# Queries and keys as two fp32r parts, and two heads in the two row halves of the TensorE array

**Profiler page.** How to read it: one execution, slowest core, us unless ns; L and a number is a source line. 1 busy time by engine, 2 the same in 40 slices (tenths; PEclk the granted TensorE clock), 3 DMA queues, 4 the chain that set the end, 5 groups by cost and what they waited for, 6 DMA issues and landing times.

```text
span 1353.4 us, 27550 instructions
## 1 busy us (share of the span) xinstructions
PE 1166.7 (86%) x8368; PEld 856.6 (63%) x8368; DVE 869.7 (64%) x2662; ACT 734.3 (54%) x1502; POOL 552.8 (41%) x611
## 2 busy tenths in 40 slices
PE   1233799999999899899999799899998899999997
PEld 1222686576667786576667686566666786676666
DVE  6897497575744497575744497575833587575733
ACT  1222346666674446666674446666673446666673
POOL 4353254434243263434243263434343364434333
PEclk9555899999999999999999999999999999999999
DMA  8344621322011621312011611312011611312011
GB/s 178 111 156 147 200 63 49 92 60 56 25 41 49 183 53 49 92 59 56 25 41 49 186 49 51 100 49 56 25 41 49 201 35 56 95 48 56 25 41 63
DMA packets 87222, 103.42 MB, mean 76 GB/s; under 512 B 13088, under 2 KB 75040, under 8 KB 87072
## 3 DMA queue, kind: packets, MB, share of 16 engines
q1 hardware_dynamic: 72352, 86.86, 22.0%
q10 hardware_dynamic: 14720, 14.68, 3.6%
HBM read 52.89 MB, written 48.24 MB: 75 GB/s over the span
## 4 chain that ended last, share of the span: by engine, by line
PE 56%; issue 14%; DVE 8%; DMA 6%; ACT 2%; POOL 2%; SPq 1%; DVEq 0%; ACTq 0%; POOLq 0%
PE bank L885 17%; PE bank L953 10%; PE bank L939 9%; PE bank L986 9%; PE bank L920 8%; DMA QS<-qk_parts 3%; PE bank L905 2%; DMA QS<-MT 2%; DVE MX L797 1%; DVE A L845 1%; DVE A L856 1%; DVE MX L800 1%; PE bank L912 1%; PE bank L929 1%; POOL A L688 1%
## 5 line engine op out<-in xcount | busy, mean ns | idle before, releaser
L729 ACT ACTIVATE PR<-bank 128x512 f32<-128x512 f32 (+3 forms) x768 | 357.0, 493 | 275.1 <-PE bank L939 270.6
L800 DVE CUSTOM_DVE_ANT_0 junk<-bank,causal 128x128 bf16<-128x128 f32 (+3 forms) x512 | 244.4, 485 | 95.9 <-issue 90.8
L688 POOL TENSOR_TENSOR A<-A,U 128x512 f32<-128x512 f32 x128 | 163.9, 1280 | 337.6 <-DVE A L856 337.6
L920 PE MATMUL bank<-KS,QS 96*128 96x512 bf16 (+3 forms) x768 | 240.2, 336 | 37.1 <-DMA QS<-qk_parts 19.7
L986 PE MATMUL bank<-WD,HI 128*128 128x256 f32 x1024 | 251.2, 312 | 15.9 <-POOL LO L692 15.9
L939 PE MATMUL bank<-QS,KS 99*128 99x512 bf16 (+3 forms) x768 | 242.1, 336 | 8.8 <-DMA QS<-MT 4.6
L885 PE MATMUL bank<-xT,WU 128*128 128x256 f32 x1536 | 247.5, 300 | 0.0
L885 PE MATMUL bank<-xT,WG 128*128 128x256 f32 x1536 | 244.5, 299 | 0.0
L885 PEld LDWEIGHTS bank<-xT,WG 128*128 128x128 f32 x1536 | 205.6, 190 | 24.6 <-issue 18.9
L797 DVE TENSOR_REDUCE MX<-bank 128x1 f32<-128x512 f32 x256 | 176.0, 688 | 69.1 <-PE bank L920 68.0
L885 PEld LDWEIGHTS bank<-xT,WU 128*128 128x128 f32 x1536 | 207.2, 191 | 20.7 <-issue 10.7
(11 more groups left out here) (86 smaller groups left out, 1275.8 us busy)
## 6 DMA issues: line engine op xcount, KB each, us to landing
KS<-qk_parts SPq DMA_DIRECT2D x32, 384.0 KB, 6.4
QS<-qk_parts SPq DMA_DIRECT2D x32, 384.0 KB, 7.2
xn_parts<-XS SPq DMA_DIRECT2D x20, 512.0 KB, 5.6
xT<-xn_parts ACTq DMA_DIRECT2D x20, 512.0 KB, 3.9
head_outputs<-OD SPq DMA_DIRECT2D x32, 256.0 KB, 2.1
qk_parts<-PR SPq DMA_DIRECT2D x16, 384.0 KB, 2.6
qk_parts<-PT SPq DMA_DIRECT2D x16, 384.0 KB, 2.6
X<-in_L_attn_encodings SPq DMA_DIRECT2D x4, 1024.0 KB, 17.4
```

The lines of the kernel that those rows point to most:

```text
L688: nc.gpsimd.tensor_tensor(A[:, i % 2, :], A[:, i % 2, :], U[:], ALU.mult).then_inc(product, 1)
L729: nc.scalar.activation(PR[:, t % 2, h, 0:512 - off], wbank[use % 2][:, 0:512 - off], ACT.Exp, scale=0.25).then_inc(w_free, 1)
L800: nc.vector.tensor_tensor_reduce(out=junk[:, use % 2, 0:w], in0=bank[:, 0:w], in1=causal[:, 512 - w:], scale=1.0, scalar=LOWEST, op0=ALU.a ...
L920: last = nc.tensor.matmul(dst[:, 0:k1 - k0], QS[0:KS_ROWS, g % 2, h, qb * P:(qb + 1) * P], KS[0:KS_ROWS, g % 2, h, k0:k1], start=True, sto ...
```

**Old kernel.**

| | before |
|---|---|
| median of three runs | 1358.56 us (1357.2 to 1360.56) |
| span of the profiled execution | 1353.4 us |
| TensorE busy | 1166.7 us, 86% |
| TensorE weight loads | 856.6 us, 63% |
| VectorE busy | 869.7 us, 64% |
| ScalarE busy | 734.3 us, 54% |
| GpSimd busy | 552.8 us, 41% |
| chain that ended last | TensorE 56%, issue 14%, VectorE 8%, DMA 6% |

**Computes.**

```python
xn = _layernorm(x, axis=-1)
# attention
qkv = xn @ w_attn + b_attn
q, k, v = jnp.split(qkv, 3, axis=-1)           # each to (B, 16 heads, S, 16)
scores = jnp.einsum('bhqd,bhkd->bhqk', q, k) / jnp.sqrt(16.)
scores = jnp.where(causal, scores, NEG_INF)
attn = jnp.einsum('bhqk,bhkd->bhqd', softmax(scores), v) @ w_proj + b_proj
# FFN
gate, up = xn @ Wg.T, xn @ Wu.T
inter = (jnp.tanh(0.7978845608 * (gate + 0.044715 * gate ** 3)) * gate * 0.5 + gate * 0.5) * up
out = x + attn + inter @ Wd.T
```

**Modification.** Queries and keys become two fp32r parts, and three products of parts remain: 48 contraction rows a head instead of 96, or 50 with the two rows of maxima instead of 99 with three. Head 2p lies in rows 0 to 63 and head 2p+1 in rows 64 to 127. The score and weights matmuls of such two heads stand next to each other in the order of steps. The high part is now made by ScalarE and the low part by VectorE, both straight from PSUM.

```diff
-RUNS_Q = ((0, 3, 0, True), (3, 2, 0, True), (5, 1, 0, True))
-RUNS_K = ((0, 3, 0, False), (3, 2, 1, False), (5, 1, 2, False))
-NTERM = 6
+NTERM = 3
 KS_ROWS = NTERM * HD
-KM_ROWS = KS_ROWS + 3
+KM_ROWS = KS_ROWS + 2
+HALF = 64
+HI_TERMS = (slice(0, 2), slice(0, 3, 2))
+LO_TERM = (2, 1)
...
-        for m, name in enumerate(("qk_first", "qk_rest", "qk_second", "qk_third")):
-            own[at + 1 + m].append((name, n))
+        own[at] += [("qk_high", n), ("qk_low", n)]
 
     def scores(g):
-        return [("scores", g, h, n) for h in range(GH) for n in range(len(CHUNKS))]
+        return [("scores", g, h, n) for pair in range(GH // 2) for n in range(len(CHUNKS)) for h in (2 * pair, 2 * pair + 1)]
+
+    def paired(own):
+
+        for n in range(0, len(own), 2):
+            own[n] = own[n] + own[n + 1]
+            own[n + 1] = []
+        return own
...
-    own = [[s] for s in scores(0)]
+    own = paired([[s] for s in scores(0)])
...
-        own = [[("weights", g, t, h)] for t in range(WSTEPS) for h in range(GH)]
+        own = paired([[("weights", g, t, h)] for t in range(WSTEPS) for h in range(GH)])
...
-                own[2 * first + 1 + n * 2 * (last - first) // (GH * len(CHUNKS))].append(s)
+                own[2 * first + 1 + (n - n % 2) * 2 * (last - first) // (GH * len(CHUNKS))].append(s)
...
-        KS = sb("KS", [P, 2, GH, S], bf16)
+        KS = sb("KS", [P, 2, GH // 2, S], f32r)
...
-        qk_dram = nc.dram_tensor("qk_parts", (2, 2, NTERM, P, S), bf16, kind="Internal").ap()
+        qk_dram = nc.dram_tensor("qk_parts", (2, 2, NTERM, P, S), f32, kind="Internal").ap()
...
-        QF = sb("QF", [P, 2, 512], f32, own)
-        PT = sb("PT", [P, 3, 512], bf16, own)
-        QS = sb("QS", [P, 2, GH, S], bf16, own)
+        PT = sb("PT", [P, 2, 512], f32r, own)
+        QS = sb("QS", [P, 2, GH // 2, S], f32r, own)
...
-                    if s[0] == "qk_third":
+                    if s[0] == "qk_low":
                         n = s[1]
                         m, which, c = qk_chunk(n)
-                        wait(sp, part3, b, NQ, n + 1)
-                        for first, count, part, changes in (RUNS_Q, RUNS_K)[which]:
-                            src = (parts_of(n)[:, part:part + count, :] if changes else
-                                   parts_of(n)[:, part:part + 1, :].to_broadcast([P, count, 512]))
-                            dst = qk_dram[m, which, first:first + count, :, c * 512:(c + 1) * 512]
-                            sp.dma_start(dst.rearrange("c p t -> p c t"), src).then_inc(spilled, 16)
+                        tokens = slice(c * 512, (c + 1) * 512)
+                        wait(sp, v_free, b, NV, vring["qk", n] + 1)
+                        sp.dma_start(qk_dram[m, which, HI_TERMS[which], :, tokens].rearrange("c p t -> p c t"),
+                                     parts_of(n)[:, 0:1, :].bitcast(f32).to_broadcast([P, 2, 512])).then_inc(spilled, 16)
+                        sp.dma_start(qk_dram[m, which, LO_TERM[which], :, tokens],
+                                     parts_of(n)[:, 1, :].bitcast(f32)).then_inc(spilled, 16)
                     elif s[0] == "stage":
...
-                        for h in (0, 2):
+                        for h in range(GH):
+                            row = HALF * (h % 2)
                             for which, dst in ((1, KS), (0, QS)):
                                 src = qk_dram[m, which].rearrange("c (r h) t -> (c r) h t", h=8)
-                                sp.dma_start(dst[0:KS_ROWS, g % 2, h:h + 2],
-                                             src[:, first + h:first + h + 2]).then_inc(staged[g % 2][h // 2], 16)
+                                sp.dma_start(dst[row:row + KS_ROWS, g % 2, h // 2, :].bitcast(f32),
+                                             src[:, first + h]).then_inc(staged[g % 2][h // 2], 16)
                     elif s[0] == "max_rows":
                         g = s[1]
...
-                        wait(sp, rows_split, b, NG, g + 1)
-                        for c in range(3):
-                            sp.dma_start(QS[KS_ROWS + c:KS_ROWS + c + 1, g % 2].rearrange("o h (q t) -> o (h q) t", t=P),
-                                         MT[:, c, :]).then_inc(rows_ready, 16)
+                        wait(sp, v_free, b, NV, vring[s] + 1)
+                        for side in range(2):
+                            for c in range(2):
+                                row = HALF * side + KS_ROWS + c
+                                sp.dma_start(QS[row:row + 1, g % 2].bitcast(f32).rearrange("o h (q t) -> o (h q) t", t=P),
+                                             MT[side * 16:side * 16 + 16, c, :].bitcast(f32)).then_inc(rows_ready, 16)
...
-                    if s[0] == "qk_third":
-                        n = s[1]
-                        wait(pool, part2, b, NQ, n + 1)
-                        nc.gpsimd.tensor_tensor(parts_of(n)[:, 2, :], QF[:, n % 2], parts_of(n)[:, 1, :],
-                                                ALU.subtract).then_inc(part3, 1)
...
-                    if s[0] == "qk_first":
+                    if s[0] == "qk_high":
                         n, use = s[1], vring["qk", s[1]]
-                        wait(act, v_free, b, NV, use + 1)
+                        m, which, c = qk_chunk(n)
+                        wait(act, v_full, b, NV, use + 1)
                         if n == 0:
                             wait(act, values_done, b, NW, 0)
                         elif n >= 4:
                             wait(act, spilled, b, NQ * SPILL, SPILL * n)
-                        nc.scalar.activation(parts_of(n)[:, 0, :], QF[:, n % 2], ACT.Copy).then_inc(part1, 1)
-                    elif s[0] == "qk_second":
-                        n = s[1]
-                        wait(act, rest1, b, NQ, n + 1)
-                        nc.scalar.activation(parts_of(n)[:, 1, :], QF[:, n % 2], ACT.Copy).then_inc(part2, 1)
+                        nc.scalar.activation(parts_of(n)[:, 0, :], vbank[use % 2][:, :], ACT.Identity,
+                                             bias=T["bqk"][:, 2 * which + m:2 * which + m + 1]).then_inc(part_hi, 1)
...
-                    if s[0] == "qk":
-                        n, use = s[1], vring[s]
+                    if s[0] == "qk_low":
+                        n, use = s[1], vring["qk", s[1]]
                         m, which, c = qk_chunk(n)
-                        wait(dve, part3, b, NQ, n - 1)
-                        wait(dve, v_full, b, NV, use + 1)
-                        nc.vector.tensor_scalar(QF[:, n % 2], vbank[use % 2][:, :],
-                                                T["bqk"][:, 2 * which + m:2 * which + m + 1],
-                                                None, ALU.add).then_inc(v_free, 1)
-                    elif s[0] == "qk_rest":
-                        n = s[1]
-                        wait(dve, part1, b, NQ, n + 1)
-                        nc.vector.tensor_tensor(QF[:, n % 2], QF[:, n % 2], parts_of(n)[:, 0, :],
-                                                ALU.subtract).then_inc(rest1, 1)
+                        wait(dve, part_hi, b, NQ, n + 1)
+                        nc.vector.scalar_tensor_tensor(out=parts_of(n)[:, 1, :], in0=vbank[use % 2][:, :],
+                                                       scalar=T["bqk"][:, 2 * which + m:2 * which + m + 1],
+                                                       in1=parts_of(n)[:, 0, :].bitcast(f32), op0=ALU.add,
+                                                       op1=ALU.subtract).then_inc(v_free, 1)
...
-                        wait(dve, rows_ready, b, NG * 48, g * 48)
-                        nc.vector.tensor_copy(MT[:, 0, :], src).then_inc(mr1, 1)
-                        wait(dve, mr1, b, NG, g + 1)
-                        nc.vector.tensor_tensor(MR[:], src, MT[:, 0, :], ALU.subtract).then_inc(v_free, 1)
-                        wait(dve, v_free, b, NV, use + 1)
-                        nc.vector.tensor_copy(MT[:, 1, :], MR[:]).then_inc(mr2, 1)
-                        wait(dve, mr2, b, NG, g + 1)
-                        nc.vector.tensor_tensor(MT[:, 2, :], MR[:], MT[:, 1, :], ALU.subtract).then_inc(rows_split, 1)
+                        wait(dve, rows_ready, b, NG * ROWS, g * ROWS)
+                        nc.vector.tensor_copy(MT[:, 0, :], src).then_inc(rows_high, 1)
+                        wait(dve, rows_high, b, NG, g + 1)
+                        nc.vector.tensor_tensor(MT[:, 1, :], src, MT[:, 0, :].bitcast(f32),
+                                                ALU.subtract).then_inc(v_free, 1)
...
-                                wait(pe, staged[g % 2][h // 2], b, 64, 32 * (g // 2 + 1))
-                            last = nc.tensor.matmul(dst[:, 0:k1 - k0], QS[0:KS_ROWS, g % 2, h, qb * P:(qb + 1) * P],
-                                                    KS[0:KS_ROWS, g % 2, h, k0:k1], start=True, stop=True)
```

(46 more changed lines are left out.)

**Effect.** The edit cost 8.5% of the run time.

The kernel with the change takes 1475.68 us (median of four runs, 1465.62 to 1483.55), the kernel before 1358.04 us: the ratio is 1.0853, with a 95% interval of 1.0806 to 1.0901. It is slower by some 118 us, and the time lies well above the range that was given.

What follows compares the result with a forecast made beforehand. TensorE was taken to bound the group stages: 1358 - 115 (pairs together) - 10 (shorter chain) + 75 (way in and out) + 15 (bank waits) = 1323 us; predicted 1325 us, range 1265 to 1400.

Steps and rivals of the forecast that it cites:

- halves run together and save 115 us: Score and weights matmuls: the two halves of a pair run together, leaving 768 streams instead of 1536, about 115 us less.
- a 128-column weights matmul between FFN matmuls delays them by only 0.04 us: TensorE group stages before the change: a 128-column weights matmul delays FFN matmuls only 0.04 us, so its load is hidden.
- the way into and out of a tile mode: Whole array to tiles and back, 60 to 125 more runs a batch: up to 0.24 us each, 75 us taken.
- the second bank of a pair: A pair needs both banks free at once, so TensorE waits more often for ScalarE or VectorE: 15 us more.
- the shorter split: Chain from projection to stored parts loses three operations, the row of maxima two: some 10 us less over four batches.
- way to a slower end: Strongest slower case: every pair pays the full way in and out, 184 us less 125 us won, about 1418 us.

**Why the forecast of 1325 us was wrong.**

**The main cause.** Going from matmuls on the whole array to a pair on its halves and back costs about 0.3 us, more than the 0.21 us that a pair of 512 columns can save, and in fp32r each pair adds about 0.1 us for its weight load. With the score and weights matmuls of the change put over the whole array, in the same pair order, the kernel took 1401.6 us instead of 1475.7: the halves alone cost 74 us net, though they do save half of the streams. Set side by side, matmul by matmul (the intervals from each start to the next, same order in both traces, us in all):

| step on TensorE | halves less whole array |
|---|---|
| first to second matmul of a pair | -120 |
| FFN matmul to attention matmul | +44 |
| attention matmul to FFN matmul | +70 |
| FFN matmul to FFN matmul | +52 |
| the rest (pair to pair, values, batch edges) | +24 |
| sum | +70 |

So 120 us are saved and 190 us paid, part of it through a lower clock. At the full clock the steps are, by their medians: from the last FFN matmul to a pair 208 ns instead of 118, and from the first FFN matmul behind it to the second 224 ns instead of 118, both nearly the same in bf16 halves (211 and 223 ns); from the second matmul of a pair of 512 columns to the FFN 428 ns in fp32r and 316 in bf16. A lone weights pair among FFN matmuls, by the median of its start times beyond the FFN's own 118 ns a matmul, adds them up:

| lone weights pair | 512 columns | 128 columns |
|---|---|---|
| bf16, whole array (before) | 448 ns | 182 ns |
| fp32r, whole array | 466 ns | 223 ns |
| bf16, halves | 518 ns | 357 ns |
| fp32r, halves (the change) | 632 ns | 453 ns |

One stream of 512 columns is about 213 ns at 0.42 ns a column. In fp32r halves a lone pair costs 632 - 213 = 419 ns beside it, in bf16 halves 305 ns, and what it saves is 213 ns at the very most, 53 ns at 128 columns. There is no width in this kernel at which that pays for a lone pair. Where two pairs of 512 columns stand together among FFN matmuls (28 places at the full clock), the way is paid once for both: they cost 933 ns in fp32r halves, 925 ns in fp32r on the whole array, and 806 ns in bf16 halves; four such streams in bf16 on the whole array (the kernel before, four places) cost 894 ns. The stage of the first scores of the second batch, from its first score matmul to its first weights matmul, has the full clock (1.00) in every kernel and gives the same order: 42.4 us before, 42.4 us with fp32r on the whole array in the old order, 44.2 us in pair order, 45.7 us with bf16 halves, 48.4 us with the change, 52.0 us with fp32r halves without the pair order.

Point by point, as the prediction had it:

- *That halves run together and save 115 us.* Right. The second matmul of a clean pair starts 3 to 5 ns after the first, and the steps inside pairs shrink by 120 us against the whole-array pairs. The Trainium skill, in "TensorE: Matmul & The Clock Gate", Part 3 (packing small matmuls), states that matmuls in different row groups start about 4 ns apart; the traces agree.
- *That a 128-column weights matmul between FFN matmuls delays them by only 0.04 us on the whole array.* Misread. The trace before has one such matmul and six FFN matmuls between 323.77 and 324.59, that is 0.82 us, of which the FFN's own are 0.70; the rest of the delay stands between the first and the second FFN matmul. The median of 20 such places is 127 ns. The FFN matmuls among themselves do hide their loads: with a load record of 190 ns each they start 117 ns apart, and 256 columns are about 107 ns of stream.
- *That the way into and out of a tile mode costs up to 0.24 us, read from the values matmuls, 75 us in all.* This is the step that failed. The reading left out a part that the trace before had: behind the values, too, the second FFN matmul comes late (six from 325.31 to 326.12, 0.81 us instead of 0.70), which makes some 0.35 us. The 0.3 us of the bf16 halves is near that. What the values could not show, with a 17-column weight (a record of 96 ns), is the load of 128 columns in fp32r (189 ns): some 0.1 us more than in bf16 for each pair, also where another pair stands just ahead of it. With bf16 in the same halves the kernel took 1387.8 us, 88 us less, and 72 of them stand in the steps right behind the pairs. The way was also taken 121 times a batch from an FFN matmul, near the top of the 60 to 125 that were counted. The price was some 190 us instead of 75. The same section of the Trainium skill says that a weight load overlaps matmuls in flight only if it goes to another row group. Between fp32r pairs the traces agree: 107 to 121 ns pass there beyond the stream (in bf16 about 10). The whole array here does not, by the FFN matmuls 117 ns apart.
- *That two fp32r parts over as many streams cost nothing more.* This failed too: the sum had no such term. With the whole array and the old order the kernel took 1397.7 us against 1361.1: 37 us, spread over many steps and only partly explained.
- *That the second bank of a pair would make TensorE wait for 15 us.* On the whole array the pair order cost 4 us, and in halves the seconds are some 76 us late in all, where they are 63 us late on the whole array. By either count, 4 us or 13, the term was of the right kind and not too small.
- *That the shorter split would give 10 us.* The projection stage fell from 26.9 to 25.3 us a batch (from its first matmul to the first score matmul, means of four), some 6 us in all. Right in kind, and lost in the rest.
- *The clock* was not in the sum. From 145 us on, 83 us are granted at the lower level after the change, against 30 us before: 53 us at half rate take at most 27 us. Among the four runs of the change, 1465.62 us goes with a mean clock of 0.947 and 1483.55 us with 0.931, that is 18 us for 0.016 x 1474 = 24 us of rate, so perhaps 20 us of the loss are the clock's (an estimate from these runs).

The steps add up: 37 us for fp32r on the whole array, 4 us for the pair order and 74 us for the halves make 115 us over the 1361.1 us that the kernel before took beside these experiments. The prediction's way to a slower end, every pair paying 0.24 us, came nearest, with the right mechanism at too low a price and nothing for fp32r; it gave 1418 us.

How the price splits follows from the steps at the full clock: some 0.3 us for each stretch on half the array among FFN matmuls, in either type, and some 0.1 us for each pair in fp32r. No run shows it by its time alone: dealing out the FFN pieces two at a time left the gap between halves and whole array at 81 us instead of 74, with more time at the lower clock. What each part of the 0.3 us is spent on is not shown. Nor is it known why fp32r costs 37 us without any halves. By the lone pairs it is 18 to 41 ns more than in bf16; over the 792 stretches of score and weights matmuls in that order this would be 14 to 32 us (an estimate), and no run tells its cause.

**What to carry to other kernels.**

Count the way in and out before splitting the array. On the whole array the loads of long matmuls ran under the stream ahead of them, and even there a 128-column matmul among FFN matmuls cost 0.13 us for 0.05 us of stream. On half the array a lone pair cost 0.3 us in bf16 and 0.42 us in fp32r beside its stream, against at most 0.21 us of stream saved, so for lone pairs between whole-array matmuls the array's concurrency did not pay at any width here; for two pairs standing together it broke even in fp32r and saved 0.09 us in bf16. And read the price of a mode up to the second matmul behind it, then add the load of the width and type that will be used: the values showed nearly the whole way, but no load of 128 columns in fp32r.

**What the runs showed of the hardware.**

The granted clock depended on more than whether TensorE's records show it busy. In the single run with fp32r halves one at a time, TensorE was busy for 30.00 of 30.00 us at the lower level (0.50, which is 1.2 GHz), and 500 us of the run were so; with the same matmuls over the whole array, 42 us. With bf16 halves in pairs it was 32 us, as on the whole array in bf16 (30 us). After the change the level fell, for example, at 345.9 us, behind a wait of 1.42 us for staged queries, and stayed low to 352.8 us while TensorE was busy for 6.73 of 6.90 us. The windows after the change (window, length, busy time of TensorE, its loads, VectorE, ScalarE and GpSimd, clock, DMA share, GB/s):

```profile
339.00:345.90 6.90, 5.64 (x44) 3.76 (x44) 0.84 (x1) 5.14 (x11) 3.23 (x5) 1.00 0.89 167
345.90:352.80 6.90, 6.73 (x30) 4.29 (x30) 4.08 (x23) 2.26 (x5) 1.72 (x3) 0.51 0.37 65
352.80:359.70 6.90, 6.82 (x48) 4.29 (x44) 4.31 (x16) 3.30 (x8) 2.33 (x4) 1.00 0.10 38
```
